# Reordered weight preparation, spare buffers for two tiles, late loads and a doubled bias row in a gated-scan and ternary block

### What does this kernel compute?

```python
def block(x):                       # LN: layernorm without weights, over the 512 columns
    h_in = LN(x)
    xn = LN(h_in) * ln_w + ln_b
    alpha = sigmoid(xn @ W_alpha.T + b_alpha)
    u = xn @ W_B.T + b_B
    h = scan(h[t] = alpha[t] * h[t-1] + u[t])          # along the sequence
    y = h @ W_C.T + b_C + D * h_in
    x1 = x + LN(y)
    q = round_to_4_bits(LN(x1) @ H)                    # H: Hadamard 512, a scale for each row
    return x1 + LN(q @ ternary(W_ffn).T)               # ternary: -1, 0, 1 times a scale for each row
```

### What was edited?

Five things. The preparation of W_alpha moves from beats 2 to 4 to beats 1 and 2, and the low parts of W_B from beat 4 to beat 3. The column copy of ln_w gets a semaphore of its own, so the first reduction on VectorE waits for the row copy alone. Tiles 2 and 3 put their float16 parts into `z16`, which is unused until beat 12. W_C, the bias of C, W_ffn, `signs` and tiles 6 and 7 are loaded behind the transpose of tile 3. The bias of C is held twice in a row (`bC2`), and both sides of the accumulating DMA are flat rows of 1024 elements. The row of ternary scales is turned into FF1, copied a beat later, and first waited for by VectorE.

```diff
-        bCb = sb("bCb", [P, DM])
+        bC2 = sb("bC2", [P, 2, DM])
+        def n_pair(t):
+            return z16[:, t % 2, :, :] if 2 <= t < G else n16[:, t % 2, :, :]
 # VectorE
             def top_of_lw():
-                dve.wait_ge(lw_loaded, 2 * 16)
+                dve.wait_ge(lw_loaded, 16)
             def low_parts(first, WT):
+                dve.wait_ge(lwc_loaded, 16)
             def prepare(s):
-                elif s == 2:
-                    top_of_rows(wa_loaded, Wa_raw, rmA, range(2))
+                elif s == 1:
+                    top_of_rows(wa_loaded, Wa_raw, rmA, range(C))
+                    row_scales(rmA, wiA, saA, "A")
                 elif s == 3:
-                    top_of_rows(wa_loaded, Wa_raw, rmA, range(2, C))
-                    row_scales(rmA, wiA, saA, "A")
+                    low_parts(0, WBT)
                 elif s == 4:
-                    low_parts(0, WBT)
+                    low_parts(C, WaT)
                     whole_bias_B()
-                    low_parts(C, WaT)
                     state_scales()
                     whole_bias_A()
             ... (beat, before the product with qs and swbc)
+                    if t14 == 0:
+                        dve.wait_ge(w_hi, 4 * C + 1)
 # TensorE
-                    pe.wait_ge(wc_loaded, 2 * 16)
+                    pe.wait_ge(wc_loaded, 3 * 16)
             def row_turn():
-                pe.wait_ge(w_hi, 4 * C - 1)
+                pe.wait_ge(w_hi, 4 * C)
-                    last = nc.tensor.matmul(FF0[:, j * P:(j + 1) * P], ones[:, :], swbc[:, j * P:(j + 1) * P],
+                    last = nc.tensor.matmul(FF1[:, j * P:(j + 1) * P], ones[:, :], swbc[:, j * P:(j + 1) * P],
-                    if t14 == 0:
-                        pe.wait_ge(w_hi, 4 * C + 1)
+                    if t14 < 2:
+                        pe.wait_ge(w_hi, 4 * C + t14)
 # ScalarE
             def high_parts(first, WT):
-                act.wait_ge(lw_loaded, 2 * 16)
+                act.wait_ge(lwc_loaded, 16)
-                nc.scalar.activation(swbc[:, :], FF0[:, :], ACT.Copy).then_inc(w_hi, 1)
+                nc.scalar.activation(swbc[:, :], FF1[:, :], ACT.Copy).then_inc(w_hi, 1)
+                elif s == 2:
+                    scale_rows("A", Wa_raw, Wa_l, wiA)
                 elif s == 4:
-                    scale_rows("A", Wa_raw, Wa_l, wiA)
                     high_parts(C, WaT)
-                elif s == 12:
+                elif s == 13:
                     row_out()
-                    wait(act, n_turned[t1 % 2], 16 * (t1 // 2))
-                    nc.scalar.activation(n16[:, t1 % 2, 0, :], n1[:, t1 % 2, :], ACT.Copy).then_inc(hi1_done, 1)
+                    if t1 >= G:
+                        wait(act, n_turned[t1 % 2], 16 * (t1 // 2))
+                    nc.scalar.activation(n_pair(t1)[:, 0, :], n1[:, t1 % 2, :], ACT.Copy).then_inc(hi1_done, 1)
 # GpSimd
-                    wait(pool, n_turned[t1 % 2], 16 * (t1 // 2))
-                    nc.gpsimd.tensor_tensor(n16[:, t1 % 2, 1, :], n1[:, t1 % 2, :], n16[:, t1 % 2, 0, :], ALU.subtract).then_inc(lo1_done, 1)
+                    if t1 >= G:
+                        wait(pool, n_turned[t1 % 2], 16 * (t1 // 2))
+                    nc.gpsimd.tensor_tensor(n_pair(t1)[:, 1, :], n1[:, t1 % 2, :], n_pair(t1)[:, 0, :], ALU.subtract).then_inc(lo1_done, 1)
-                        pool.wait_ge(wc_loaded, 2 * 16)
+                        pool.wait_ge(wc_loaded, 3 * 16)
-                    pool.dma_start(pair, bCb.rearrange("p (a d) -> p a d", a=1).broadcast_to([P, 2, DM]),
+                    pool.dma_start(pair.rearrange("p a d -> p (a d)"), bC2.rearrange("p a d -> p (a d)"),
                                    accum_op=ALU.add).then_inc(biased[t6 // 2 % 2], 16)
 # SyncE
-                    sp.dma_start(lwc, ...).then_inc(lw_loaded, 16)
+                    sp.dma_start(lwc, ...).then_inc(lwc_loaded, 16)
             load(4)
-            sp.dma_start(WC_raw[:, :, :], WC.rearrange("(j p) d -> p j d", p=P)).then_inc(wc_loaded, 16)
-            load(5)
-            sp.dma_start(bCb[:, :], row(bC)).then_inc(wc_loaded, 16)
-            sp.dma_start(FW_raw[:, :, :], FW.rearrange("(j p) d -> p j d", p=P)).then_inc(fw_loaded, 16)
-            for n in range(C + 2, 2 * C):
-                load(n)
-            sp.dma_start(S128[:, :], signs[:, :]).then_inc(fw_loaded, 16)
+            load(C + 1)
+            def late_loads():
+                sp.dma_start(WC_raw[:, :, :], WC.rearrange("(j p) d -> p j d", p=P)).then_inc(wc_loaded, 16)
+                for n in range(2):
+                    sp.dma_start(bC2[:, n, :], row(bC)).then_inc(wc_loaded, 16)
+                load(C + 2)
+                sp.dma_start(FW_raw[:, :, :], FW.rearrange("(j p) d -> p j d", p=P)).then_inc(fw_loaded, 16)
+                load(C + 3)
+                sp.dma_start(S128[:, :], signs[:, :]).then_inc(fw_loaded, 16)
             def beat(s):
                 ... (behind the transpose of n for tile s-1)
+                if s == C:
+                    late_loads()
```

More of the change, by code:

```diff
@@ L162, in gated_scan_ternary_block @@
         z_turned = [sem(f"z_turned{n}") for n in range(2)]
-        (lw_loaded, lb_loaded, ident_loaded, row_loaded, d_loaded, wc_loaded, fw_loaded, memset_done, prep_v, w_scaled,
+        (lw_loaded, lwc_loaded, lb_loaded, ident_loaded, row_loaded, d_loaded, wc_loaded, fw_loaded, memset_done, prep_v, w_scaled,
          w_turned, w_hi, w_lo, wlb_done, sums_done, top_done, wc_hi, top_spread, diag_done, bnx_done, aggx_done, tx_done,
@@ L169, in gated_scan_ternary_block @@
          fev_done, bnf_done, aggf_done, tf_done, shf_done, shift_done, final_done) = [sem(n) for n in (
-            "lw_loaded", "lb_loaded", "ident_loaded", "row_loaded", "d_loaded", "wc_loaded", "fw_loaded", "memset_done", "prep_v",
+            "lw_loaded", "lwc_loaded", "lb_loaded", "ident_loaded", "row_loaded", "d_loaded", "wc_loaded", "fw_loaded", "memset_done", "prep_v",
             "w_scaled", "w_turned", "w_hi", "w_lo", "wlb_done", "sums_done", "top_done",
@@ L891, in _ @@
                 if j == 1:
-                    sp.dma_start(lwc, lw.rearrange("(j p) -> p j", p=P), allow_slow_non_contiguous=True).then_inc(lw_loaded, 16)
+                    sp.dma_start(lwc, lw.rearrange("(j p) -> p j", p=P), allow_slow_non_contiguous=True).then_inc(lwc_loaded, 16)
                     load(2)
@@ L935, in beat @@
                     sp.dma_start_transpose(nT[:, par, :, :, i * P:(i + 1) * P].rearrange("p h c t -> p (h c) t"),
-                                           n16[:, t % 2, :, :].rearrange("p h d -> p (h d)")).then_inc(n_turned[t % 2], 16)
+                                           n_pair(t).rearrange("p h d -> p (h d)")).then_inc(n_turned[t % 2], 16)
+                if s == C:
+                    late_loads()
             beats(sp, beat, 17)
```

### Where does the old version spend its time?

The page is one execution under the profiler, slowest core; times in us unless marked ns, Lnnn a source line. Parts: engine busy times, 40 slices in busy tenths (PEclk is TensorE's granted clock), DMA queues, the critical chain, the costliest instruction groups (busy, mean ns, idle before and its releaser), DMA issues.

```text
span 1272.3 us, 22325 instructions
## 1 busy us (share of the span) xinstructions
PE 1196.1 (94%) x6249; PEld 573.7 (45%) x6249; DVE 1149.3 (90%) x3129; ACT 1110.9 (87%) x1840; POOL 1111.7 (87%) x1249
## 2 busy tenths in 40 slices
PE   1998999999999999999999999999999999999963
PEld 1444444444444444444444444444444444444431
DVE  5677999999999999999999999999999999998886
ACT  4868999999999989999899999998999999898853
POOL 4788999899999989999999899999989999998862
PEclk8999999999999999999999999999999999999975
DMA  8355887788788877887887888888878877886443
GB/s 259 83 91 92 158 170 151 157 156 159 156 164 158 155 153 158 169 151 159 157 166 152 158 158 158 157 166 151 157 158 155 170 150 162 156 160 136 100 107 84
DMA packets 399020, 191.39 MB, mean 150 GB/s; under 512 B 347056, under 2 KB 347184, under 8 KB 398896
## 3 DMA queue, kind: packets, MB, share of 16 engines
q1 hardware_dynamic: 381488, 156.41, 59.4%
q0 software_dynamic: 17408, 33.56, 16.3%
HBM read 38.90 MB, written 33.55 MB: 57 GB/s over the span
## 4 chain that ended last, share of the span: by engine, by line
DVE 30%; POOL 25%; PE 25%; issue 10%; DMA 6%; ACT 2%; SPq 1%; POOLq 0%; DVEq 0%; ACTq 0%
PE AL L540 7%; PE UU L540 7%; PE YY L557 7%; POOL dx L846 4%; POOL rs L816 4%; DMA qT<-q 3%; POOL dx L853 3%; DVE FF L399 3%; POOL rs_y L861 3%; DVE st_f L416 3%; DVE YY L387 3%; PE FF L569 2%; DVE z L379 2%; DVE xt L453 2%; POOL WC_raw L842 2%
## 5 line engine op out<-in xcount | busy, mean ns | idle before, releaser
L557 PE MATMUL YY<-WCT,hT 128*128 128x512 f16 x1536 | 357.3, 383 | 0.0
L540 PE MATMUL AL<-nT,WaT 128*128 128x512 f16 x1536 | 352.4, 379 | 0.0
L540 PE MATMUL UU<-nT,WBT 128*128 128x512 f16 x1512 | 348.4, 380 | 3.0 <-DVE hf L370 1.9
L540 PEld LDWEIGHTS AL<-nT,WaT 128*128 128x128 f16 x1536 | 150.3, 98 | 181.2
L540 PEld LDWEIGHTS UU<-nT,WBT 128*128 128x128 f16 x1512 | 147.9, 98 | 182.3 <-issue 3.5
L816 POOL TENSOR_TENSOR rs<-ve,pw 128x4 f32<-128x4 f32 x142 | 169.5, 1194 | 58.0 <-DVE ve L446 51.0
L557 PEld LDWEIGHTS YY<-WCT,hT 128*128 128x128 f16 x1536 | 146.3, 99 | 155.2 <-issue 6.0
L857 POOL TENSOR_TENSOR hT<-hf,hT 128x512 f16<-128x512 f32 x128 | 178.9, 1398 | 7.8 <-ACT hT L721 7.8
L824 POOL TENSOR_TENSOR n<-n 128x512 f16<-128x512 f32 x128 | 173.7, 1357 | 13.2 <-ACT n L745 11.0
L846 POOL TENSOR_TENSOR dx<-dx,Dbc 128x512 f32<-128x512 f32 x128 | 163.0, 1273 | 0.0
L370 DVE TENSOR_TENSOR_SCAN hf<-al,hf,UU 128x512 f32<-128x512 f32 x120 | 152.5, 1271 | 0.1
(11 more groups left out here) (138 smaller groups left out, 2255.9 us busy)
## 6 DMA issues: line engine op xcount, KB each, us to landing
xt<-in_L_attn_x_dram SPq DMA_DIRECT2D x128, 256.0 KB, 3.3
dx<-bCb POOLq DMA_DIRECT2D x64, 512.0 KB, 5.6
out_dram<-ob SPq DMA_DIRECT2D x128, 256.0 KB, 3.4
nT<-n SPq DMA_TRANSPOSE x128, 3.1
zT<-z SPq DMA_TRANSPOSE x128, 3.4
qT<-q SPq DMA_TRANSPOSE x128, 4.2
hf<-in_L_attn_W_B_w_dram SPq DMA_DIRECT2D x4, 256.0 KB, 5.4
hf<-in_L_attn_W_alpha_w_dram SPq DMA_DIRECT2D x4, 256.0 KB, 6.0
```

The source lines that it names most:

```text
L540: last = nc.tensor.matmul(bk[:, :], WT[:, wh, c, (a % G) * P:(a % G + 1) * P], nT[:, i_par, nh, c, :], start=p == 0 and c == 0, stop=p == ...
L557: last = nc.tensor.matmul(YY[n % 2][:, :], hT[:, par, hh, c, i * P:(i + 1) * P], WCT[:, wh, c, :], start=c == 0 and hh == 0 and wh == 0, s ...
```

### What were the times without the change?

| what | value |
|---|---|
| measured time, median of 3 runs | 1270.69 us (1270.12 to 1276.01) |
| the profiled execution's own time | 1274.1 us |
| span of the profiled core | 1272.3 us |
| granted TensorE clock, mean | 0.979 |
| busy: PE / DVE / ACT / POOL | 1196.1 / 1149.3 / 1110.9 / 1111.7 us |
| chain that ended last: DVE / POOL / PE / issue / DMA | 30% / 25% / 25% / 10% / 6% |
| all DMA packets; of the software queue (the bias of C) | 399020; 17408 (33.56 MB), 16.3% of 16 engines |
| `dx<-bCb`, 64 issues of 512 KB | 5.6 us to landing |
| `WC_raw<-W_C`, 1024 KB; `FW_raw<-W_ffn`, 1024 KB | 8.5 us; 10.2 us to landing |

### What was expected?

The prediction took TensorE and VectorE as busy behind the fill, so the pipeline shifts with it, TensorE losing about 1% to other engines' stretches. 1270.7 - 5.5 - 3 = 1262.2, so 1262 us, 8 times in 10 between 1254 and 1269.

### What happened to the run time?

The edit saved 1.3% of the run time.

The changed kernel took 1258.07 us (median of 4 runs, 1256.4 to 1259.52), the kernel before 1272.16 us in the same comparison (4 runs, 1270.12 to 1276.01). The ratio is 0.9869, with a 95% interval of 0.9849 to 0.9889, so about 14 us less. The prediction said 1262 us, between 1254 and 1269.

What follows compares the result with a forecast made beforehand.

Steps and rivals of the forecast that it cites:

- the fill's term: Before TensorE's first projection: two waits go, 3.5 + 2.8 = 6.3 us, less 0.5 to 1 for late W_C, 5.5 us net.
- the steady term: Steady part, DMA issue on GpSimd in every second beat: only beats that GpSimd or DMA lead profit, 3 us.
- the 1% that TensorE lost: Steady part: full windows hold 531 matmuls, others 519, so some 10 us go to stretches led by VectorE, GpSimd and DMA.
- the shorter issue on GpSimd: Steady part, accumulating DMA: issue costs 0.80 us in one stretch; half the descriptors may halve it, 0.2 us for each beat.
- the relief of the DMA engines: Steady part: half the descriptors may also relieve the DMA engines; no separate size given.
- Both waits that were to go: Fill: VectorE's 7.33 us for the ln_w column copy, counted 3.5 us; ScalarE's 2.84 us for a buffer of n, counted 2.8.
- half a microsecond: Fill, beat 0: GpSimd's products and its wait for D keep about this much of the roughly 4 us earlier W_B scaling.
- The feared way to a slower kernel: W_C, W_ffn, tiles 6 to 11 land late; TensorE idles some 10 us before the turns; about 1276 us; slower 0.08.

### Why was the prediction right, and which terms were off?

The time and its direction were forecast rightly (1262 us, measured 1258.07), but the gain was not: 8.5 us forecast, 14.1 measured. The sum had two terms, 5.5 us in the fill and 3 us in the steady part. Both mechanisms are there. The steady one was worth over twice as much; the fill's was worth less, and a gain that had not been priced, of about 4 us, came in its place. That the time fell inside the range is in part luck: the fill's term was 2 to 4 us too high, the steady term 4 us too low, and the unpriced gain of 4 us happened to fill the hole that the first had left.

A "beat" here is the work on one tile in each stage, 9.08 us of TensorE's time. The "steady beats" are the 118 beats from the first ternary product to the last projection; before them lies the fill.

**The main cause: the doubled bias row, some 7 us in the steady part.** Put into the kernel before alone, it lowered the time to 0.9954 of the kernel before (about 6 us), and the steady beats from 1089.6 to 1083.8 us. With it alone taken out, the changed kernel took 0.9936 of the kernel before instead of 0.9869 (1266.46 us instead of 1258.07), and the steady beats 1089.2 instead of 1082.0 us. The prediction had counted 3 us here. It found the 1% that TensorE lost, and it named both the shorter issue on GpSimd and the relief of the DMA engines, but it counted the gain as the time saved in the beats that these two lead. It took the issue for 0.80 us and hoped for half; from the issue's start to the next operation it was 0.81 us before and 0.66 us after, and its whole span 1.24 and 0.93 us. What made the gain larger are two effects that meet in one place, TensorE's wait for the transposed q:

- *The loop of the other engines was slower than TensorE by a hair.* VectorE, GpSimd and ScalarE took 18.21 us for two beats, TensorE 18.16 us. So the time left for q's transpose, from its issue to the product that reads it, shrank by 0.05 us every two beats, from 5.95 to about 5.6 us over thirteen beats in the beats that matter. With the doubled row, GpSimd's results behind the issue come 0.31 us earlier, the loop falls under 18.16 us, and the 5.95 us hold.
- *Every 8 or 18 beats a transpose of q lands late.* Laid beat by beat, eight such tiles are the same in the kernel before and the changed one, and seven of them in all ten traces. In the beat looked at closely the transpose shared the DMA engines with the accumulating DMA, issued 0.5 to 1.1 us before it. The transpose took 7.01 us to its product with rows of 512 values, and 6.42 us with rows of 1024. The accumulating DMA itself landed in 5.0 instead of 5.6 us (medians).

Each stall is what the late transpose takes less the time that is left. Between 120 and 1180 us TensorE's idle time ahead of the ternary products that is put down to q's transpose fell from 10.2 to 3.5 us. Here are those rows of the view of waits (what waited, for what: us in total, times, longest), first of the kernel before:

```profile
PE FF L569 <- DMA qT<-q: 10.2, 10, 1.8
```

and of the changed kernel:

```profile
PE FF L579 <- DMA qT<-q: 3.5, 8, 1.1
```

The two effects were parted by two runs. The long DMA with GpSimd's work cut by a quarter of one operation in every second beat needed 1086.7 us for the steady beats, and the short DMA with an added fill of 128x384 values on GpSimd needed 1087.8 us. Both good things together gave 1082.0 us, neither of them 1089.2 us. So the fast loop alone is worth 2.5 us, and the short DMA adds 4.7 us once the loop is fast. A fill of 128x256 values cost only 0.8 us, since it left the loop just at TensorE's pace. Above that pace each further bit costs in full. With 128x384 values the time left shrank by 0.09 us every two beats, and the cost was 5.8 us; with 128x512 by 0.20 us, and 12.6 us. Over 59 pairs of beats that shrinking makes 5.3 and 11.8 us by a rough estimate. This is a threshold at the pace of the slower party; a share of busy time would have been linear from the start.

The pages agree in part. The Trainium skill, page "DMA: Bandwidth & Descriptors", section "SWDGE vs HWDGE vs iDMA", says that a core of GpSimd writes the descriptors of such a DMA in software, and that a DMA engine serves its queues in turn and changes over only between packets, which are preferably 4096 bytes at most. The first agrees with the trace: 8192 fewer packets over 64 DMAs came with 0.31 us less for each issue. Whether the turn-taking is what delays q's transpose no run here shows. The section "Anatomy of one DMA — SWDGE (gpsimd) path" of that page says that many descriptors can be made before their cost shows. Here it showed, at 1.24 against 0.93 us, and the measurement decides.

**The fill up to the first projection: 5.5 us forecast, 3.3 us left behind it in the profiled run, 1.1 to 3.3 us in all traces.** Both waits that were to go went as said. VectorE began to reduce ln_w at 5.77 instead of 12.14 us, and ScalarE's high part of tile 2 came at 21.59 instead of 27.35 us without a wait. TensorE's first projection began at 30.42 instead of 34.83 us, 4.4 us earlier. What came off that, and off the forecast, is two things. The next wait on the path was GpSimd's for D (1.31 us, until 15.56 us), for which, with GpSimd's products, the prediction had allowed half a microsecond. And TensorE, after 7.93 us without work, ran the first projection at half clock throughout: 5.28 us, where it took 4.24 us before. The windows of the changed kernel show it (granted clock third from the end of the row):

```profile
23.00:30.00 7.00, 0.00 (x0) 0.00 (x0) 5.85 (x14) 5.20 (x10) 6.19 (x6) 0.68 0.54 90
30.00:36.00 6.00, 5.58 (x14) 2.00 (x15) 3.84 (x16) 3.15 (x7) 2.54 (x4) 0.52 0.98 306
```

0.52 is about the lower level, 1.2 of 2.4 GHz. In the kernel before, the turns of W_alpha ran until 33.7 us, right ahead of the projection; the change moved them to 19 to 22.5 us, so the early preparation left TensorE idle, and the projection ran at the lower clock. In the kernel before the clock was as low during the turns (0.50 from 30 to 34.8 us) and came up in the projection (0.63 from 34.8 to 39 us). All eight traces with the new fill show the slow projection (4.25 to 5.28 us for the 12 matmuls, after 7.7 to 8.2 us without work); the kernel before with the doubled row alone took 2.75 us, the time at full clock. The profiled run is the best of the eight: the turns of W_C that follow began at 38.21 us in it, at up to 40.37 us in the others, and at 41.50 us in the kernel before. W_C, asked for at 27.70 us, landed 5.8 us later, and its turns followed the projection without a wait. The feared way to a slower kernel (late weights) did not come.

**Not seen: the row of ternary scales, about 4 us.** The prediction did not price this piece of the diff at all. In the kernel before, ScalarE waited 2.77 us in beat 12 for TensorE to turn that row, which TensorE did only behind a product of 12 matmuls. That made tile 1's z late enough for its transpose to collide with the accumulating DMA: it took 6.0 us, and TensorE stood idle for 3.46 us. With this piece alone undone, the changed kernel ran level with its own trace up to 95.5 us, and the first ternary product then came at 112.4 instead of 107.7 us, 1.4 us of it, by an estimate from the granted clock of 0.68 over 4.4 us, by matmuls at a lower clock. The time rose from 1258.07 to 1264.30 us. From the turn of that row to the first ternary product it took 13.8 us, the kernel before 12.4 and 12.9 us in two traces, and the traces with the new turn 9.2 to 9.5 us but for one of 10.4, so the piece was worth about 3 to 4.6 us. The first ternary product as a whole varied from 107.7 to 111.1 us among the traces that had all of the new fill, so the fill's gain as a whole, row included, is 3.5 to 7 us.

Just those tiles have a late transpose because, as far as the traces show, one packet of an instruction queue runs beside it. In the changed kernel 8 of 56 transposes issued behind an accumulating DMA had such a packet within 6 us; they landed in 6.2 to 6.9 us, the 48 others in 4.5 to 5.6 us. No run moved the packet, so this is a coincidence seen in all ten traces and not a cause shown. In two of the kernels GpSimd's wait ahead of the DMA in such a beat was 0.70 instead of 0.30 us; that was not traced further.

### What carries over to other kernels?

When all engines are nearly as busy, read the period of each loop from the chain (same row, two beats apart) and compare it with the busiest engine's: a loop that is slower by 0.05 us in 18 uses up the time that a rare late transfer needs. Time saved in the loop pays until it is under the busiest engine's pace, and nothing beyond it: here a fill that ended just at that pace cost 0.8 us and the next larger one 5.8 us. Before explaining a gain in the fill by one trace, look how much the same fill varies from trace to trace (here 3.4 us). Where one row of data is read several times by a DMA, hold it several times in a row if the memory is there: here half as many rows, twice as long, shortened both the issue (1.24 to 0.93 us) and the transfer (5.6 to 5.0 us). An in-order engine that copies out another's late side product passes that wait on to its main work; put the copy a beat later, and make the consumer wait.

### What was not expected of the hardware?

- Halving the rows of an accumulating DMA of 512 KB (from 256 of 2 KB to 128 of 4 KB, by the packet counts 17408 and 9216 for 64 DMAs) took 0.31 us off its span on GpSimd and 0.6 us off its landing.
- The operations that follow such an issue on GpSimd start nearly as usual but show longer spans (`hT` 1.62 us instead of 1.17 in the kernel before, 1.46 after); their results come later until the engine next goes idle.
- The DMA transpose of 128x512 float16 values took from 2.4 to 7.4 us to land in the kernel before and up to 6.9 us in the changed one.
- One packet of an instruction queue (q8, some 16 KB, about 0.9 us of one DMA engine) within 6 us of the issue went with every landing over 6.2 us of a transpose of q behind an accumulating DMA, in ten traces; the others took 4.3 to 6.2 us.
